# A decoder layer whose weights are centred and folded ahead, with x also loaded transposed

### What is the reference?

```python
def _layernorm(x, eps=1e-05):
    return (x - mean(x)) / sqrt(var(x) + eps)

def attn(q, k, v):                      # bank: k, v are 1024 x 128
    scores = einsum('btd,nd->btn', q, k)
    norm = linalg.norm(scores, axis=-1, keepdims=True)
    return einsum('btn,no->bto', gelu(scores / norm * sqrt(1024)), v)

def xattn(query, key, value, Wq, bq, Wk, bk, Wv, bv):
    q, k, v = query @ Wq.T + bq, key @ Wk.T + bk, value @ Wv.T + bv
    return softmax(q @ k.T) @ v

def ffn(hidden, rms_weight, gate_w, w1, w2, w3):
    h = rms_weight * (hidden * rsqrt(mean(hidden ** 2) + 1e-06))
    top_w, top_i = top_k(softmax(h @ gate_w.T), 2);  top_w /= sum(top_w)
    return hidden + sum over k of top_w[k] * (w2 @ (silu(w1 @ h) * (w3 @ h)))[top_i[k]]

x = x + attn(_layernorm(x), bank_k, bank_v)
x = x + xattn(_layernorm(x), ctx, ctx, Wq, bq, Wk, bk, Wv, bv)
x = x + ffn(_layernorm(x), rms_weight, gate_w, w1, w2, w3)
```

### Which lines change?

The mean is taken out of the weights instead of the data. A matrix `centre` (identity minus 1/128, with the sign turned) is multiplied on both sides of the Gram matrix and into the bank's keys, so x itself is the query of the bank. The query and key weights become one product, with the biases folded; the row scale of the second norm is applied to the scores. x comes in a second, transposed copy, three groups deep; the residual is carried transposed (`x1T`, `x2T`), and rows are made from it for the statistics only. The router's logits are no longer scaled before the choice. Some work moves between engines (the residual and the copy of the values to ACT, the small additions to DVE), the loop is unrolled, the context and the turned queries are double buffered, and the orders of the steps differ. The core of the diff:

```diff
+            def load_xT(g):
+                wait(sp, s["x1T_ready"], g - XB + 1)
+                sp.dma_start(xT_s[:, g % XB, :], xT[:, g * W:(g + 1) * W]).then_inc(xT_in[g % XB], 16)
+
+            def load_c(g):
+                wait(sp, s["vc_done"], g - CB + 1)
+                sp.dma_start(cT[:, g % CB, :], ctxT[:, g * GT * SK:(g + 1) * GT * SK]).then_inc(c_in[g % CB], 16)
...
+                if g + 1 < NG:
+                    load_xT(g + 1)
                 for e in splits(g):
                     load_expert(e)
-
-                sp.wait_ge(s["vc_done"], g)
-                sp.dma_start(cT[:], ctxT[:, bass.ds(g * (GT * SK), GT * SK)]).then_inc(s["c_in"], 16)
-
-            for g in range(1, LOOP0):
-                load_next(g)
-            fill(0)
-            with sp.Fori(LOOP0, LOOP1) as g:
-                load_next(g)
-            fill(1)
-            for g in range(LOOP1, NG):
-                load_next(g)
+                load_c(g)
+                if g == FILL_0:
+                    fill(0)
+                if g == FILL_1:
+                    fill(1)
...
+            def prep_gram(g):
+                wait(pe, s["kb_ready"], g - 2)
+                if g == 0:
+                    pe.wait_ge(s["gram_ready"], 1)
+                pe.wait_ge(xT_in[g % XB], 16 * (g // XB + 1))
+                for j in range(GT):
+                    mm = nc.tensor.matmul(gbank[:, j * P:(j + 1) * P], xT_s[:, g % XB, j * P:(j + 1) * P], gram[:],
+                                          start=True, stop=True)
+                mm.then_inc(s["qG_done"], 1)
...
+            def attn_bias(g):
+                pe.wait_ge(s["m_ready"], g + 1)
+                nc.tensor.matmul(gbank[:, 0:GT * SK], u_s[:], cT[:, g % CB, :], start=True, stop=True).then_inc(s["u_done"], 1)
...
-            def attn_query(g):
-                if at(g, ROUTE - 1):
-                    pe.wait_ge(s["counts_copied"], 1)
-                wait(pe, s["shifted_ready"], g)
-                pe.wait_ge(s["h2T_copied"], g + 1)
-                nc.tensor.matmul(qbank[:], wq_s[:], h2T[:], start=True, stop=True).then_inc(s["q2_done"], 1)
...
+            def router_rows(g):
+                wait(pe, s["bn2"], most(g + 2))
+                pe.wait_ge(s["x2T_ready"], g + 1)
+                for j in range(GT):
+                    mm = nc.tensor.transpose(abank[:, j * P:(j + 1) * P], x2T[:, j * P:(j + 1) * P], ident[:])
+                mm.then_inc(s["x2_rows"], 1)
...
-            steps = [[(attn_probs, -2)],
-                     [(attn_rows, -1), (attn_keys, -1), (prep_transpose, 1)],
-                     [(prep_gram, 1), (attn_out, -2)],
-                     [(attn_transpose, -1)],
-                     [(attn_query, -1), (prep_normed, 1)],
-                     [(attn_scores, -1), (attn_vals, -1)],
-                     [(router_transpose, -2)],
+            steps = [[(prep_gram, 1)],
+                     [(attn_probs, -2), (attn_rows, -1)],
+                     [(attn_keys, -1)],
+                     [(attn_out, -2)],
+                     [(prep_normed, 1), (attn_bias, -1)],
+                     [(router_rows, -2), (attn_scores, -1)],
+                     [(attn_vals, -1)],
...
+                pe.wait_ge(s["kT_in"], 16)
+                pe.wait_ge(s["setup_ready"], 1)
+                for c in range(2):
+                    mm = nc.tensor.matmul(sbank[c][:], centre[:], kT_s[:, c * W:(c + 1) * W], start=True, stop=True)
+                mm.then_inc(s["kc_centred"], 1)
+                pe.wait_ge(s["gram_a_ready"], 1)
+                nc.tensor.matmul(gbank[:, P:2 * P], gram_a[:], centre[:], start=True, stop=True).then_inc(s["gram_c"], 1)
+                pe.wait_ge(s["gram_b_ready"], 1)
+                nc.tensor.matmul(gbank[:, 2 * P:3 * P], centre[:], gram_b[:], start=True, stop=True).then_inc(s["gram_cc"], 1)
+
+            def fold():
+
+                pe.wait_ge(s["setup_ready"], 2)
+                nc.tensor.matmul(abank[:, 0:P], wk_s[:], wqn[:], start=True, stop=True)
+                nc.tensor.matmul(abank[:, P:2 * P], wk_s[:], bqn[:], start=True, stop=True)
+                nc.tensor.matmul(abank[:, 2 * P:2 * P + 1], wqn[:], bk_s[:], start=True, stop=True)
+                nc.tensor.matmul(abank[:, 3 * P:3 * P + E], centre[:], gw_s[:], start=True, stop=True).then_inc(s["folded"], 1)
...
-            def copy_qT(g):
-                act.wait_ge(s["qT_done"], g + 1)
-                wait(act, s["qG_done"], g)
-                nc.scalar.copy(qT[:], tbank[:]).then_inc(s["qT_copied"], 1)
...
+            def key_bias(g):
+                act.wait_ge(s["u_done"], g + 1)
+                wait(act, s["probs_ready"], g)
+                nc.scalar.copy(raw[:], gbank[:, 0:GT * SK].rearrange("p (j k) -> p j k", j=GT)).then_inc(s["kb_ready"], 1)
+
+            def values(g):
+                act.wait_ge(s["vc_done"], g + 1)
+                wait(act, s["o2_done"], g)
+                nc.scalar.copy(vc[:], tiles_of(vbank)[0:SK]).then_inc(s["vc_ready"], 1)
 
             def exps(g):
-                act.wait_ge(s["shifted_ready"], g + 1)
-                wait(act, s["pT_done"], g)
-                wait(act, s["den_done"], g)
-                nc.scalar.activation(probs[:], shifted[:], ACT.Exp).then_inc(s["exp_done"], 1)
+
+                act.wait_ge(s["least_ready"], g + 1)
+                wait(act, s["probs_ready"], g)
+                for j in range(GT):
+                    t = nc.scalar.activation(raw[:, j, :], negsc[:, j, :], ACT.Exp, scale=-1.0, bias=least[:, j:j + 1],
+                                             accum_out=den[:, j:j + 1])
+                t.then_inc(s["exp_done"], 1)
...
+            def residual(g):
+
+                act.wait_ge(s["z_terms"], g + 1)
+                act.wait_ge(s["h0_ready"], g + 1)
+                for t in range(g * GT, (g + 1) * GT):
+                    j = t - g * GT
+                    z = nc.scalar.activation(xa[:, t, :], xa[:, t, :], ACT.Identity, scale=z_scale[:, j:j + 1], bias=z_shift[:, j:j + 1])
+                z.then_inc(s["z_done"], 1)
...
+                    act.wait_ge(s["gram_c"], 1)
+                    nc.scalar.copy(gram_b[:], gbank[:, P:2 * P]).then_inc(s["gram_b_ready"], 1)
+                    act.wait_ge(s["gram_cc"], 1)
+                    nc.scalar.copy(gram[:], gbank[:, 2 * P:3 * P]).then_inc(s["gram_ready"], 1)
+                    act.wait_ge(s["kc_centred"], 1)
+                    for c in range(2):
+                        nc.scalar.copy(kT_hi[:, c * W:(c + 1) * W], sbank[c][:]).then_inc(s["kT_hi_ready"], 1)
...
-            def center(g):
-
-                if isinstance(g, int) and g < 3:
+                dve.wait_ge(var_sem, g + 1)
+
+            def norms(g):
+                if g < 3:
                     dve.wait_ge(s[("x0_in", "x1_in", "xr_in")[g]], 16)
-                stats(g, st1, mv1, s["bn1"], s["mean1"], xt)
-                dve.wait_ge(s["mean1"], g + 1)
-                wait(dve, s["qT_done"], g)
-                for j in range(GT):
-                    t = V.tensor_scalar(q[:, j, :], xt(g, j), mv1[:, j, 0:1], None, ALU.subtract)
-                t.then_inc(s["q_ready"], 1)
...
+                V.tensor_tensor(x1T[:, g % 2, :], xT_s[:, g % XB, :], obank[:], ALU.add).then_inc(s["x1T_ready"], 1)
...
+                    t = V.scalar_tensor_tensor(out=negsc[:, j, :], in0=qbank[:, cols], scalar=rstd2[:, j:j + 1],
+                                               in1=raw[:, j, :], op0=ALU.mult, op1=ALU.add)
+                t.then_inc(s["negsc_ready"], 1)
+                dve.wait_ge(s["negsc_ready"], g + 1)
+                V.tensor_reduce(least[:], negsc[:], AX.X, ALU.min).then_inc(s["least_ready"], 1)
...
+                V.tensor_tensor(probs[:], raw[:], spread(rden[:, :], 2, SK), ALU.mult).then_inc(s["probs_ready"], 1)
...
+                V.scalar_tensor_tensor(out=x2T[:], in0=vbank[:], scalar=bv_s[:], in1=x1T[:, g % 2, :],
...
+            def rows3(g):
+                dve.wait_ge(s["r3_ready"], g + 1)
                 wait(dve, s["z_done"], g)
-                if at(g, last):
-                    dve.wait_ge(s["h3_kept"], g)
-                wait(dve, s["h3T_done"], g)
-                for j in range(GT):
-                    t = V.tensor_scalar(h0[:, j, :], xt(g, j), mv3[:, j, 0:1], rstd3[:, j:j + 1], ALU.subtract, ALU.mult)
+                V.tensor_scalar(z_scale[:], rstd3, 1.0, None, ALU.add)
+                V.tensor_copy(both[:, g * GT:(g + 1) * GT], both3)
+                V.scalar_tensor_tensor(out=z_shift[:], in0=mv3[:, :, 0], scalar=-1.0, in1=rstd3,
...
+                    t = V.tensor_scalar(hk_rows[:, g * GT + j, 0:D], xa[:, g * GT + j, :], mv3[:, j, 0:1], both3[:, j:j + 1],
...
-            order = [(add_bank, -1), (norms, 1), (norm2, -1), (normed, 1), (add_attn, -2), (norm3, -2), (shift, -1),
-                     (copy_h3T, -2), (values, -1), (keep_rows, -2), (copy_hnT, 1), (center, 2), (scale_logits, -2), (sums, -1)]
```

(36 more changed lines are left out.)

### What did one profiled run look like?

How to read it: one execution, slowest core, us unless ns; L and a number is a source line. 1 busy time by engine, 2 the same in 40 slices (tenths; PEclk the granted TensorE clock), 3 DMA queues, 4 the chain that set the end, 5 groups by cost and what they waited for, 6 DMA issues and landing times.

```text
span 470.0 us, 9451 instructions
## 1 busy us (share of the span) xinstructions
PE 397.3 (85%) x2370; PEld 320.0 (68%) x2371; DVE 318.7 (68%) x1002; ACT 214.8 (46%) x408; POOL 241.3 (51%) x279
## 2 busy tenths in 40 slices
PE   4679999779999869885888999999999999999800
PEld 4445567547676646563777899888899999999700
DVE  1437487617878866363679887777788888888645
ACT  2325575338373616241553455454455555555400
POOL 3133356161625167688142777677633378873432
PEclk9889999979999979896699999999999999999955
DMA  8510218902112901111011222222212341214153
GB/s 249 156 59 1 72 61 179 173 4 69 25 47 67 165 25 59 34 55 45 22 29 36 75 85 75 73 73 73 74 51 88 102 142 48 56 48 114 51 190 89
DMA packets 42814, 36.89 MB, mean 78 GB/s; under 512 B 4987, under 2 KB 37704, under 8 KB 42792
## 3 DMA queue, kind: packets, MB, share of 16 engines
q1 hardware_dynamic: 38248, 27.28, 23.9%
q0 software_dynamic: 4544, 9.35, 6.0%
HBM read 20.02 MB, written 16.59 MB: 78 GB/s over the span
## 4 chain that ended last, share of the span: by engine, by line
PE 35%; POOL 13%; DVE 10%; issue 6%; DMA 3%; ACT 0%; DVEq 0%; POOLq 0%; ACTq 0%; SPq 0%
PE s L394 16%; POOL hrows L1236 9%; PE gb L591 6%; PE gb L593 3%; POOL yrows L1276 3%; DVE xa L1103 2%; PE tb L588 2%; PE vb L588 2%; PE ab L588 2%; PE o_acc L564 1%; DMA hrows<-hk,pos 1%; DMA yrows<-ysb,target 1%; POOL rstd L1143 1%; DVE ysb L1064 1%; DMA hk<-yrows 1%
## 5 line engine op out<-in xcount | busy, mean ns | idle before, releaser
L1276 POOL DMA_INDIRECT yrows<-ysb,target x78 | 75.3, 965 | 72.1 <-DVE ysb L1064 63.4
L591 PE MATMUL gb<-w,turned_hi 112*128 x312 | 98.7, 366 | 1.4 <-DVE ysb L1064 1.4
L1236 POOL DMA_INDIRECT hrows<-hk,pos x64 | 62.3, 974 | 22.1 <-issue 21.2
L645 ACT ACTIVATE shared<-s 128x512 f32<-128x512 f32 x64 | 38.2, 598 | 76.2 <-PE s L394 76.0
L394 PE MATMUL s<-w_hi,hT_hi 128*128 x156 | 68.4, 439 | 2.4 <-DVE hT_lo L1052 1.6
L593 PE MATMUL gb<-w,turned_lo 112*128 x312 | 69.9, 224 | 0.0
L412 PE MATMUL o_acc<-shared,vN_s 128*128 128x512 f32 x128 | 68.6, 628 | 0.1
L591 PEld LDWEIGHTS gb<-w,turned_hi 112*128 112x128 f32 x312 | 61.1, 196 | 6.6 <-issue 1.7
L593 PEld LDWEIGHTS gb<-w,turned_lo 112*128 112x128 f32 x312 | 60.0, 192 | 0.0
L394 PE MATMUL s<-w_hi,hT_lo 128*128 x156 | 57.4, 368 | 0.0
L394 PE MATMUL s<-w_lo,hT_hi 128*128 x156 | 57.3, 368 | 0.0
(11 more groups left out here) (164 smaller groups left out, 856.3 us busy)
## 6 DMA issues: line engine op xcount, KB each, us to landing
hrows<-silu SPq DMA_DIRECT2D x6, 838.5 KB, 13.0
hrow<-hrows SPq DMA_DIRECT2D x78, 64.5 KB
hk<-yrows SPq DMA_DIRECT2D x8, 512.0 KB, 4.1
w_raw<-w13T SPq DMA_DIRECT2D x8, 448.0 KB, 3.7
out<-xa SPq DMA_DIRECT2D x8, 256.0 KB, 2.3
w_raw<-w2T SPq DMA_DIRECT2D x8, 224.0 KB, 4.2
yrows<-ysb,target POOLq DMA_INDIRECT x78, 2.3
cT<-ctxT SPq DMA_DIRECT2D x8, 154.0 KB, 2.3
```

The source lines that it names most:

```text
L591: nc.tensor.matmul(gbank[:, 0:2 * P], aT_hi[:, u, c, :], w2_2[:, bass.ds(at_c, 2 * P)], start=(c == 0), stop=False)
L645: nc.scalar.activation(gated[:, c % 2, :], sbank[c % 2][:], ACT.Gelu).then_inc(s["gelu_done"], 1)
L1236: G.indirect_dma_start(hrows[h], bass.IndirectOffsetOnAxis(pos[k][:, t:t + 1], 0), hk_rows[:, t, :], None).then_inc(scattered[h][k], 16)
L1276: G.indirect_dma_start(yrows[m // FT], bass.IndirectOffsetOnAxis(target[:, m:m + 1], 0), ysb[:, m % FU, :], None).then_inc(y_free[m % FU], 16)
```

### How fast was the old version?

| | before |
|---|---|
| median of 3 runs | 471.21 us (469.84 to 471.39) |
| profiled execution | 471.93 us, its span 470.0 us |
| PE busy | 397.3 us (85%) |
| DVE busy | 318.7 us (68%) |
| ACT busy | 214.8 us (46%) |
| POOL busy | 241.3 us (51%) |
| share of PE in the chain that ended last | 35% |
| share of POOL in it | 13% |

### What happened to the run time?

Slower: a run takes 2.1% more time than it did.

The changed kernel took 480.52 us (median, 479.97 to 481.85) against 471.24 us: a ratio of 1.0208 with a 95% interval of 1.0179 to 1.0236. It is 2.1% slower. The profiled execution spans 480.0 us against 470.0.

What follows compares the result with a forecast made beforehand. PE, nearly full, bounds the group loop; from the sixth turn POOL's serial row sends set when experts begin. Terms -8 -2 +5 -2 -4 +4 = -7, with some 3 us for shrinking waits -10: 461 us, range 451 to 469.

Steps and rivals of the forecast that it cites:

- the hole beside the fill: Before the product at 97.18 us: all engines idle 6.11 us beside the zero fill of hrows; only 2 us counted as gain.
- tiles 0 to 15: Expert tiles after the first, near 225 us: some 245 us, said to be hardly touched; no term in the sum.
- Turn 6: DVE work finding the positions stands behind more group work, so row sends start some 3 to 4 us later in their turn.
- The turn: Steady turn of the group loop, 21.96 us before: about 1.6 us less PE work, 8 us over five full turns.
- The terms of that work: PE per turn: q transposes (0.60 us), h2 transposes (priced alike) and query product (1.02) go; key bias product (some 0.5) comes.
- The first product: First product of rows, at 16.90 us before: 5 us later, for added Gram matrix products, copies and bank centring.
- turn 1: Start of the loop: of the 5 us delay, the lighter first turn gives 2 back.
- From the first send to the first expert product: 168.69 to 225.39 us, 56.7 us: two reciprocal-root calls and six small steps leave POOL, about 4 us less.
- The rival that the prediction priced: PE waits 1.5 us each turn for softmax, code load hole comes twice: about 475 us; slower given 0.07.

### Why was the prediction wrong?

The prediction said 461 us, faster, from a sum of -10 us; measured were 480.5 us, 2.1% slower.

**Main cause.** The kernel is slower because two new waits cost more than the lighter turns gave. The first is the transposed x, a new load that PE needs at the start of every turn: it was issued right behind the three zero fills of `hrows` (838.5 KB each) in the same DMA queue, and PE stood 12.95 us for it in turn 3. With the fill issued one group later, and nothing else, the kernel took 469.67 us (ratio 0.9971 to the kernel before, 0.995 to 0.9992), 10.9 us less. The second is the order of the last group's leftovers (its softmax, its router steps and the choice of the second half) beside the first expert tiles: with these moved earlier alone the kernel took 471.63 us (ratio 1.0002), 8.9 us less. Each repair alone brings the kernel to within 0.3% of the one before, so neither wait is the whole cause. By what the repair gave back the load is the larger; against the kernel before, which already had a hole of 6.11 us at its fill, the hole grew by 6.8 us and the first sixteen expert tiles by 7.8. Third is the order of the routing on DVE: with the copy of the experts' counts moved ahead of a wait for ACT it took 478.5 us, 2.0 us less. With all three it took 455.84 us, 3.2% below the kernel before (ratio 0.9676). Whether the kernel before would have gained from a later fill as well was not run, so how much of the 3.2% belongs to the folded weights alone is open.

**The step that failed: the hole beside the fill.** The prediction saw the 6.11 us hole of PE near 97 us in the kernel before, thought it might be code loading, and counted 2 us of it as a gain. It was the fill: ACT waited 8.4 us for an expert's weights that stood behind it, and PE for ACT. Instead of shrinking by 2 us the wait of PE grew by 6.8, to 12.95. Loading of the longer code was not the reason, as the hole went with the same code when only the fill was later. The change put a second, more urgent load behind the same fill, ahead of the weights, and turn 3 became longer rather than shorter. It was readable ahead: the diff has the order of issue, and the trace before had the wait of ACT. With only the transposed x put ahead of the fill, ACT stood 10.04 us for the weights, PE 7.64 us for ACT, and the kernel took 475.4 us: two loads hid behind one fill, and the second would have bitten as soon as the first was cured. In the Trainium skill, the page "DMA: Bandwidth & Descriptors", section "Queues, rings and completion order", says that the transfers issued by SP go through one row of rings, one ring on each DMA engine, and that each engine consumes the descriptors of a ring in order. The trace agrees: a 256 KB load of x behind the fill took 14.08 us in the chain, where the median of the eight loads of this kind is 7.6. The fill held it up before that too, as SP spent 7.17 us on issuing the three transfers.

**The step that was left out: tiles 0 to 15.** The prediction said that the expert tiles were hardly touched, and its sum has no term for them. They run beside the leftovers of the last group, whose order had changed, and took 57.5 us instead of 49.7. PE waited 3.5 us for the last probabilities and 2.7 us for the choice of the second half, and from 225 to 245 us the granted clock averaged 0.60 (0.50 and 0.70) against 0.84 before (0.67 and 1.00). 0.50 is the level of 1.2 GHz, 1.00 that of 2.4. With the leftovers earlier the stretch took 48.75 us although PE still stood 10.8 us ahead of tile 0: it was the gaps between the first tiles, which came from the order, that kept the clock low. The page "TensorE: Matmul & The Clock Gate" of the Trainium skill, section "Part 1: The HAM clock gate (the "warmup" mystery)", says "the default state is throttled, and activity releases the throttle." The windows agree.

**Turn 6, about right.** The prediction let the row sends start 3 to 4 us later in their turn. Measured from the rows of the bank result in that turn it was 15.3 us instead of 12.4, so 2.9 us, or 4.8 with the 1.88 us that these rows waited for DVE. From the choice of the experts to the first send it became 17.8 us instead of 11.6, so 6.2 us, but the choice itself began earlier in the turn. 3.8 us of it was DVE standing for a copy on ACT, and with the counts taken before that wait the first send came 3.9 us sooner.

**What was right.** The turn lost 2.0 us (19.93 against 21.96), where 1.6 us of PE work and a wait were forecast. The terms of that work (0.60, 0.60 and 1.02 less some 0.5) add to 1.7, and with the 0.68 us that the new product took to 1.5; the wait of 0.7 to 0.9 us a turn before the transposes of the normalised rows is gone. The first product came 2.8 us later (19.72 against 16.90), where 5 were forecast, but turn 1 then stood 4.5 us behind, where 3 were. Both vary: over the seven traces with this opening the first product came at 19.71 to 21.34 us and the rows of turn 1 1.7 to 4.5 us behind the kernel before, so this term can't be called right or wrong from one trace. From the first send to the first expert product it was 52.2 us instead of 56.7, 4.5 us shorter, where 4 were forecast. The rival that the prediction priced, a wait of 1.5 us for the softmax in every turn, was small where it was priced: 0.7 us was the longest wait for the probabilities in turns 1 to 5. Later it was not: 5.12 us in turn 7, behind which PE stood 10.8 us for the first rows anyway, and the 3.5 us in tile 1.

The sum of the differences between the two traces: +4.5 at turn 1, +1.3 up to turn 4 (the hole, less the shorter turns), -5.5 from there to the choice (two shorter turns, and a choice that begins earlier in its turn), +6.2 to the first send, -4.2 to tile 0, +7.8 in tiles 0 to 15, together +10.1.

### What carries over to other kernels?

A new load has a place in a queue, not only a size: before pricing it, read which transfers are issued just ahead of it and how long they take, and put bulk transfers that nobody waits for yet behind the small ones that the next turn needs. An engine that stands for such a load passes its wait on (ACT stood 10.04 us and PE 7.64 us for ACT, with only x ahead of the fill), so a hole that a trace puts down to one engine should be followed to the DMA behind it. When steps at the seam of two stages change, the seam is priced on its own: here waits of 6.2 us came with 7.8 us lost and a lower clock.

### What did the runs show of the hardware?

- The six fills of 838.5 KB, in rows of 516 bytes (129 numbers), took a median of 14.3 us each from issue to landing. The first three, together with the loads around them, kept the DMA engines 93.5% busy from 70 to 100 us at a mean of 160 GB/s. I had not expected a background fill to be the longest wait of the kernel.
- Tiles 0 to 15 lost 7.8 us with PE waits on probabilities and choice of 6.2 us. In tiles 0 to 2 of the changed kernel the clock was 0.50 throughout, and tile 1 to tile 2 took 8.8 us (228.75 to 237.51) against 5.4 (226.68 to 232.08). The clock before was 0.55 in that stretch, so this difference is the wait of 3.5 us; the clock differs in the tiles behind it, from 235 to 245 us, with 0.70 against 1.00.
- Against the changed kernel the edits of the fill, the leftovers and the counts gained 2.3%, 2.0% and 0.7% alone, and 5.2% together (each ratio over 1.0208): losses that lie one behind the other on a path add, even though PE stood 10.8 to 12.4 us idle ahead of tile 0 in the changed kernel and in all six edited ones. That idle time belongs to the sends of POOL, which no edit shortened: from the first send to tile 0 it was 50.8 us in the changed kernel and the same with all three edits.
